# Attention scores by row block with the rows stationary, and every destination row through memory

## The diff under test

The scores are computed by block of 128 rows: the block of `h_t` is the stationary operand and `wa` (8 columns: source and destination of four heads) the moving one. The source scores so come out with rows on partitions and are copied once. The destination scores are copied, turned by one transpose behind the first hidden product, copied again and stored; all four heads are loaded back from memory, head 0 and 1 first. The spread of head 0, its three pieces, the helper constants and the six filler products ahead of `turn_h(2)` are gone, and `turn_h(3)` now stands behind the first scores call.

```diff
...
         WT = alias("w0_t", [P, HEADS, FK, FK, P], fp32, "dst_rows", 4 * 3 * N)
-        WAX = alias("wa_spread", [P, FK, 4, P], fp32, "dst_rows", 4 * N)
         HT = alias("h_t", [P, FK, N], fp32, "probs_hi")
-        SD = alias("src_dst_rows", [P, BANK], fp32, "probs_hi_t")
-        DS = alias("dst_split", [P, BANK], fp32, "adj_rows", 4 * N)
+        DC = alias("dst_columns", [P, HEADS, NB], fp32, "probs_hi_t")
+        DR = alias("dst_in_rows", [HEADS * NB, P], fp32, "probs_hi_t", 4 * UNITS)
         WS = alias("w0_split", [P, 2, FK, HEADS * F], fp16, "hidden_split")
...
         o = 0
-        AX = alias("a_columns", [P, 4, HEADS, FK], fp32, "h1_t", o)
-        o += 4 * 4 * HEADS * FK
+        AX = alias("a_columns", [P, 2, HEADS, FK], fp32, "h1_t", o)
+        o += 4 * 2 * HEADS * FK
+        WA = alias("wa", [P, FK, 2 * HEADS], fp32, "h1_t", o)
+        o += 4 * 2 * HEADS * FK
         AR = alias("a_rows", [2 * HEADS * FK, P], fp32, "h1_t", o)
...
         MAXT, MAXB = R[0:1, 0:P], R[:, BANK:BANK + 2]
-        WAP = R[:, 2 * BANK:2 * BANK + FK * 4 * HEADS].rearrange("p (k q h) -> p k q h", k=FK, q=4)
-        DSP, SRT = R[:, 2 * BANK:3 * BANK], R[:, 3 * BANK:4 * BANK]
+        WAP = R[:, 2 * BANK:2 * BANK + FK * 2 * HEADS].rearrange("p (k s h) -> p k s h", k=FK, s=2)
+        WARM = R[:, 3 * BANK:3 * BANK + P]
+        SC = R[:, 0:NB * 2 * HEADS].rearrange("p (b s h) -> p b s h", b=NB, s=2)
+        DCT = R[0:HEADS * NB, 3 * BANK:3 * BANK + P]
         AC = [(R if q < EARLY else Q)[:, q % EARLY * F:(q % EARLY + 1) * F] for q in range(NB)]
...
                 else:
-                    sp.wait_ge(dst0_spread, 1)
+                    sp.wait_ge(x_var_ready, 4)
                 sp.dma_start(X1[:, :], x[b * P:(b + 1) * P, :]).then_inc(xres_in, 16)
...
-                if ib == 1:
-                    sp.wait_ge(pieces_ready, 1)
-                else:
+                if past(ib, 2):
                     sp.wait_ge(logits_ready, 4 * ib - 4)
...
-            sp.wait_ge(sd_ready, 1)
-            for c in range(4):
-                sp.dma_start(dst_dram[:, BANK * c:BANK * (c + 1)], SD[32 * c:32 * c + HEADS, :])\
-                    .then_inc(dst_stored, 16)
-            sp.wait_ge(dst_stored, 64)
+            sp.wait_ge(dst_rows_ready, 1)
+            sp.dma_start(dst_dram.rearrange("h (b i) -> (h b) i", i=P), DR[:, :]).then_inc(dst_stored, 16)
+            sp.wait_ge(dst_stored, 16)
...
+            load_dst(0)
             load_dst(1)
+            load_adj(1, 1)
             sp.wait_ge(w_lo_ready, 2)
...
             load_dst(3)
-            load_dst(0)
-            load_adj(1, 1)
             transpose_hi(0, 0)
...
                 act.wait_ge(a_turned, 1)
-                for q in range(4):
-                    last = nc.scalar.activation(AX[:, q, :, :], AXP[:, :, 0 if q == 3 else 1, :], ACT.Copy)
-                last.then_inc(a_ready, 1)
+                nc.scalar.activation(AX.rearrange("p s h c -> p h s c"), AXP, ACT.Copy).then_inc(a_ready, 1)
...
             h_high(1)
-            act.wait_ge(sd_summed, 1)
-            nc.scalar.activation(SD[:, :], DSP, ACT.Copy).then_inc(sd_ready, 1)
+            act.wait_ge(scores_ready, 1)
+            nc.scalar.activation(DC.rearrange("p h b -> p b h"), SC[:, :, 1, :], ACT.Copy).then_inc(dst_columns_ready, 1)
+            nc.scalar.activation(src.rearrange("p (b h) -> p b h", h=HEADS), SC[:, :, 0, :], ACT.Copy)\
+                .then_inc(src_ready, 1)
+            act.wait_ge(dst_turned, 1)
+            nc.scalar.activation(DR[:, :], DCT, ACT.Copy).then_inc(dst_rows_ready, 1)
             h_high(2)
-            act.wait_ge(src_transposed, 1)
-            nc.scalar.activation(
-                src[:, :].rearrange("p (c q h) -> p c q h", c=4, h=HEADS),
-                SRT.rearrange("p (q c r) -> p c q r", q=4, c=4)[:, :, :, 3 * HEADS:4 * HEADS],
-                ACT.Copy).then_inc(src_ready, 1)
             h_high(3)
...
-                rows = D[:, h, :]
                 if u == 0:
                     act.wait_ge(src_ready, 1)
-                    act.wait_ge(dst0_spread, 1)
-                    rows = R[:, :]
-                if 1 <= u <= HEADS:
+                if u < HEADS:
                     act.wait_ge(dst_in[h], 16)
...
                     act.wait_ge(probs_lo_ready, u - HEADS + 1)
-                nc.scalar.activation(E[:, h, :], rows, ACT.Prelu, bias=src[:, u:u + 1],
+                nc.scalar.activation(E[:, h, :], D[:, h, :], ACT.Prelu, bias=src[:, u:u + 1],
                                      alpha=SLOPE).then_inc(leaky_ready, 1)
...
-            def scores(c):
-
-                pe.wait_ge(ht_ready, c + 1)
-                for k in range(FK):
-                    last = nc.tensor.matmul(DSP, WAX[:, k, c, :], HT[:, k, BANK * c:BANK * (c + 1)],
-                                            start=(c == 0 and k == 0), stop=(c == 3 and k == FK - 1))
-                if c == 3:
-                    last.then_inc(sd_summed, 1)
+            def scores(g):
+
+                pe.wait_ge(ht_ready, g + 1)
+                for b in range(4 * g, 4 * g + 4):
+                    for k in range(FK):
+                        last = nc.tensor.matmul(SC[:, b, :, :], HT[:, k, b * P:(b + 1) * P], WA[:, k, :],
+                                                start=(k == 0), stop=(k == FK - 1))
+                if g == 3:
+                    last.then_inc(scores_ready, 1)
...
                              start=True, stop=True).then_inc(w_max_spread, 1)
-            keep_warm(6)
             turn_h(2)
...
             scores(0)
+            turn_h(3)
             scores(1)
-            turn_h(3)
             scores(2)
...
-            def src_columns():
-
-                pe.wait_ge(sd_ready, 1)
-                for q in range(4):
-                    last = nc.tensor.transpose(SRT[:, P * q:P * (q + 1)], SD[:, P * q:P * (q + 1)], ident[:, :])
-                last.then_inc(src_transposed, 1)
-
-            def spread_dst0():
-
-                pe.wait_ge(pieces_ready, 1)
-                pe.wait_ge(src_ready, 1)
-                for c in range(4):
-                    rows = slice(32 * c, 32 * c + 3 * HEADS)
-                    last = nc.tensor.matmul(R[:, BANK * c:BANK * (c + 1)],
-                                            SEL[rows, 0:1].to_broadcast([3 * HEADS, P]), DP[rows, :],
-                                            start=True, stop=True)
-                last.then_inc(dst0_spread, 1)
+            def turn_dst():
+
+                pe.wait_ge(dst_columns_ready, 1)
+                nc.tensor.transpose(DCT, DC.rearrange("p h b -> p (h b)"), ident[:, :]).then_inc(dst_turned, 1)
...
                 if g == 0:
-                    src_columns()
-                if g == 2:
-                    spread_dst0()
+                    turn_dst()
             pe.wait_ge(hw_lo_ready, GROUPS)
...
                                                ALU.mult, ALU.subtract).then_inc(h_lo_ready, 1)
-
-            def pieces():
-
-                vec.wait_ge(sd_ready, 1)
-                rest = SD[:, :]
-                for late in (late1, late2):
-                    link(nc.vector.tensor_scalar(DP[:, :], rest, 1.0, None, ALU.mult))
-                    link(nc.vector.scalar_tensor_tensor(DS[:, :], DP[:, :], late[:, :], rest, ALU.mult, ALU.add))
-                    rest = DS[:, :]
-                nc.vector.tensor_scalar(DP[:, :], rest, 1.0, None, ALU.mult).then_inc(pieces_ready, 1)
...
             nc.vector.tensor_scalar(w_scale[:, :], MAXB[:, 1:2], W_SCALE, None, ALU.mult).then_inc(w_scale_ready, 1)
-            vec.wait_ge(wa_zeroed, 1)
             vec.wait_ge(wa_summed, 1)
-            for c in range(4):
-                last = nc.vector.tensor_copy(WAX[:, :, c, 32 * c:32 * c + 4 * HEADS],
-                                             WAP.rearrange("p k q h -> p k (q h)"))
-            last.then_inc(wa_ready, 1)
+            nc.vector.tensor_copy(WA[:, :, :], WAP.rearrange("p k s h -> p k (s h)")).then_inc(wa_ready, 1)
             x_norm(3)
...
             h_low(1)
-            pieces()
             vec.wait_ge(b1_in, 16)
...
```

More of the change, by code:

```diff
@@ L97, in gnn_kernel @@
         zero_row = place("row_zeros", [1, P], fp16)
-        SEL = place("pick_rows", [P, HEADS], bf16)
         small = place("small", [P, 44], fp32)
@@ L111, in gnn_kernel @@
         stat, mv = column(6), column(2)
-        late1, late2 = column(1), column(1)
         w_scale = column(1)
         w1_most, l2_inv, l2_scale, l2_out = column(1), column(1), column(1), column(1)
-        DP = alias("dst_pieces", [P, BANK], bf16, "x1")
         ONES = place("ones", [P, 2], bf16)
@@ L200, in gnn_kernel @@
         a_turned, a_ready, w_turned, wt_ready = sem("a_turned"), sem("a_ready"), sem("w_turned"), sem("wt_ready")
-        wa_summed, wa_zeroed, wa_ready = sem("wa_summed"), sem("wa_zeroed"), sem("wa_ready")
+        wa_summed, wa_ready = sem("wa_summed"), sem("wa_ready")
```

(5 more changed lines are left out.)

## What the kernel has to compute

```python
h = jnp.maximum(_layernorm(x, axis=-1), 0.0)          # x: 2048 x 256
ht = (h @ W).reshape(N, 4, 256).transpose(1, 0, 2)    # W: 256 x 1024
src = jnp.einsum('hnd,hd->hn', ht, a[:, :256, 0])
dst = jnp.einsum('hnd,hd->hn', ht, a[:, 256:, 0])
e = leaky_relu(src[:, :, None] + dst[:, None, :], 0.01) + adj[None]
x = x + jnp.einsum('hij,hjd->hid', softmax(e, -1), ht).mean(0)
h = jnp.maximum(_layernorm(x, axis=-1), 0.0)
x = x + (adj != 0) @ (h @ W1 + b1) / (adj != 0).sum(0)[:, None]
```

## The kernel as it stood

| what | value |
|---|---|
| time, median of 3 runs (lowest to highest) | 548.75 us (548.46 to 551.19) |
| the profiled execution: its time, its span | 545.96 us, 544.0 us |
| TensorE busy, granted clock over the span | 501.8 us (92%), 0.981 |
| VectorE busy, ScalarE busy | 433.9 us (80%), 417.4 us (77%) |
| chain that ended last, by engine | PE 31%, ACT 23%, DMA 20%, issue 13%, DVE 11% |
| hidden products L690: instructions, busy, mean | 192, 43.3 us, 380 ns |
| load of one head's destination rows (1 MB), median from issue to landing | 5.5 us |

### Its profile

The page is one execution under the profiler, slowest core; times in us unless marked ns, Lnnn a source line. Parts: engine busy times, 40 slices in busy tenths (PEclk is TensorE's granted clock), DMA queues, the critical chain, the costliest instruction groups (busy, mean ns, idle before and its releaser), DMA issues.

```text
span 544.0 us, 7950 instructions
## 1 busy us (share of the span) xinstructions
PE 501.8 (92%) x3050; PEld 311.3 (57%) x3050; DVE 433.9 (80%) x623; ACT 417.4 (77%) x336; POOL 46.9 (9%) x52
## 2 busy tenths in 40 slices
PE   6998889797979958999998999899998899999997
PEld 6843335464546534565564556565665466667786
DVE  7568879997987389899888999898899699865031
ACT  3478979997989569999898999899998999611000
POOL 3100000020201020202020102102020202000000
PEclk8899999899989988999999999999999999999999
DMA  8027437999999969999999999999999999995031
GB/s 307 33 80 310 88 67 138 222 197 229 212 217 185 227 113 232 206 235 201 228 191 239 185 230 219 214 222 223 224 197 228 200 223 198 188 201 166 1 108 49
DMA packets 283911, 101.10 MB, mean 186 GB/s; under 512 B 270657, under 2 KB 281041, under 8 KB 281313
## 3 DMA queue, kind: packets, MB, share of 16 engines
q1 hardware_dynamic: 283840, 100.59, 88.7%
q10 hardware_dynamic: 32, 0.01, 0.0%
HBM read 28.58 MB, written 4.10 MB: 60 GB/s over the span
## 4 chain that ended last, share of the span: by engine, by line
PE 31%; ACT 23%; DMA 20%; issue 13%; DVE 11%; SPq 1%; DVEq 0%; ACTq 0%
DMA probs_hi_t<-probs_hi 18%; PE ps_q L702 10%; ACT logits L505 9%; ACT logits L513 6%; ACT probs_hi L521 6%; PE ps_q L711 4%; DVE logits L993 4%; PE ps_q L745 4%; PE ps_leaky L745 3%; PE ps_q L690 3%; DVE probs_lo L1002 2%; PE ps_q L730 2%; PE ps_leaky L613 1%; PE ps_q L731 1%; DVE h_w_split L983 1%
## 5 line engine op out<-in xcount | busy, mean ns | idle before, releaser
L702 PE MATMUL ps_q<-h_w_split,probs_hi_t 128*128 128x512 f16 x1024 | 235.7, 384 | 23.8 <-DMA probs_hi_t<-probs_hi 22.3
L702 PEld LDWEIGHTS ps_q<-h_w_split,probs_hi_t 128*128 128x128 f16 x1024 | 99.6, 99 | 138.8 <-DMA probs_hi_t<-probs_hi 26.8
L1002 DVE SCALAR_TENSOR_TENSOR probs_lo<-logits,small,probs_hi 128x2048 f16<-128x2048 f32 x64 | 150.3, 2349 | 2.9 <-ACT probs_hi L521 1.7
L521 ACT ACTIVATE probs_hi<-logits,small 128x2048 f16<-128x2048 f32 x64 | 127.6, 1994 | 25.5 <-DMA probs_hi_t<-probs_hi 23.6
L993 DVE CUSTOM_DVE_ANT_0 logits<-logits,adj_rows 128x2048 f32<-128x2048 f32 x64 | 145.9, 2280 | 0.5 <-DMA adj_rows<-in_adj 0.4
L513 ACT ACTIVATE logits<-logits,small 128x2048 f32<-128x2048 f32 x64 | 127.7, 1995 | 13.9 <-DVE small L993 13.5
L711 PE MATMUL ps_q<-h_w_split,probs_lo_t 128*128 128x256 f16 x1024 | 124.0, 275 | 5.6 <-DMA probs_lo_t<-probs_lo 5.6
L505 ACT ACTIVATE logits<-dst_rows,src_bias 128x2048 f32<-128x2048 f32 x63 | 125.5, 1992 | 0.0
L711 PEld LDWEIGHTS ps_q<-h_w_split,probs_lo_t 128*128 128x128 f16 x1024 | 100.2, 99 | 32.5 <-DMA probs_lo_t<-probs_lo 6.6
L413 POOL TENSOR_SCALAR small<-small 128x1 f32<-128x1 f32 x16 | 29.8, 1865 | 381.2 <-DVE small L1029 381.2
L690 PE MATMUL ps_q<-w_split,h_split 128*128 128x512 f16 x192 | 43.3, 380 | 4.5 <-DVE h_w_split L983 4.4
(11 more groups left out here) (129 smaller groups left out, 307.7 us busy)
## 6 DMA issues: line engine op xcount, KB each, us to landing
adj_rows<-in_adj SPq DMA_DIRECT2D x16, 1024.0 KB, 6.3
dst_rows<-dst_scratch SPq DMA_DIRECT2D x4, 1024.0 KB, 5.5
x_all<-in_x SPq DMA_DIRECT2D x4, 512.0 KB, 6.6
x<-in_x SPq DMA_DIRECT2D x16, 128.0 KB, 2.8
out<-out_rows SPq DMA_DIRECT2D x16, 128.0 KB, 1.8
x_scratch<-x SPq DMA_DIRECT2D x15, 128.0 KB, 2.7
w_raw<-in_L_gnn_W SPq DMA_DIRECT2D x1, 1024.0 KB, 7.5
probs_hi_t<-probs_hi SPq DMA_TRANSPOSE x64, 4.8
```

What stands on the lines that cost most here:

```text
L521: nc.scalar.activation(PA[:, h % 2, :], E[:, h, :], ACT.Copy, scale=rinv[:, h:h + 1])\
L702: last = nc.tensor.matmul(ACC[parity][:, :], TA[:, e, b, :], H[:, h, b, :], start=(h == 0 and b == 0), stop=False)
L1002: nc.vector.scalar_tensor_tensor(PB[:, h % 2, :], E[:, h, :], rinv[:, h:h + 1], PA[:, h % 2, :], ALU.mult, ALU.subtract).then_inc(probs_lo ...
```

## Measured

Run time went up by 2.4%.

The kernel became slower: 563.72 us median of 4 runs (557.11 to 565.69) against 548.61 us (547.13 to 551.19); ratio 1.024, 95% interval 1.019 to 1.028. Timed again later beside the experiments it took 558.92 us (557.41 to 559.09) against 548.73 us, ratio 1.018 (1.012 to 1.024). The first profiled execution of the changed kernel, the slowest of its four at 565.69 us, fell in a slower state, and the first ratio leaves it out.

What follows compares the result with a forecast made beforehand. The start-up chain through TensorE (feature transposes, scores, first hidden products) was taken as the bound, with all later work hanging on it. 548.75 + 4.5 = 553.2 us; predicted 553.0 us, range 549.0 to 557.5.

Steps and rivals of the forecast that it cites:

- mechanism of the start-up: Start-up on TensorE: thin score passes keep the clock low, so scores and first hidden product come late; all moves by 4 to 5 us.
- only half of the thin passes at half clock: Start-up scores on TensorE: if half of 64 thin passes run at 0.23 us each, scores end about 2.5 to 3.5 us later.
- All at full clock: Start-up scores on TensorE: 64 thin passes take 7.5 us; with 2.3 us of fillers gone, scores end up to 1 us earlier.
- the waits behind the scores: Start-up: first hidden product at half clock adds 1.3 us; ScalarE waits behind it for transposed destination scores before its splits.
- the trip through memory: Start-up, head 0's destination scores stored and loaded back: ScalarE stands 2 us, VectorE sets the pace, 0.3 to 0.5 us counts.
- a delay in start-up: From the first hidden products on the chain is closed, so the start-up delay, 4.5 us in the sum, reaches the end almost whole.
- The fillers: Start-up on TensorE, ahead of the scores: dropping the six filler products saves 2.3 us.

## Afterwards

### Why the prediction was right and wrong

The forecast was 553.0 us (549.0 to 557.5), slower by over 0.5% with a chance of 0.68. The kernel is slower, at 563.7 us and, timed again, 558.9 us: both outside the range. The mechanism of the start-up was named; its size was not, and the growth behind the start-up was not foreseen.

**The main cause of the measured outcome**, shown for the start-up: turned round, the score products are 64 TensorE passes, each with a full weight load and 8 columns behind it, and while they run the granted clock is 0.50, 1.2 GHz. In the trace of 558.8 us they took 13.67 us, 0.214 us a pass, where the wide scores had taken 7.3 us. With the six fillers put back, the first sixteen met the full clock and took 0.116 us each, until the clock fell again. From that row all 64 at full clock would take 7.4 us, an estimate; so the clock, and not the number of passes, makes nearly all of the difference. With fillers ahead and a wide product put behind each thin one the clock stayed full, and with twice the products the scores took 12.0 us, less than the 13.67 us. With the wide scores kept and head 0 through memory, the kernel took 551.0 us; the changed kernel, with the thin scores and what comes with them, took 7.9 us more. Of the 10.2 us by which it is slower than the kernel before, the start-up accounts for 6.7 us in the trace. The other 3.5 us arise behind it, and their cause is open.

**The step that failed first: only half of the thin passes at half clock.** In the trace of the kernel before, the clock was full under 32 thin products that form `wa` and fell behind them. The prediction put a thin pass at 0.117 us, and at 0.23 us at half clock, and let half of the 64 run low, so that the scores would end 2.5 to 3.5 us later. All 64 ran low, in both traces of the changed kernel: they began at the low clock and it did not rise while they ran. In the faster trace the first hidden product started 4.6 us late. Counted from start to start, the scores took 13.4 instead of 7.0 us, +6.4; the last feature transposes, now at half clock, +0.9; the fillers gone, -2.2; and the transposes ahead of the scores -0.5, in sum +4.6. The price of a pass was nearly right (0.116 and 0.214 us).

Two of the forecast's sums do not come out of its own terms. Half of the passes low is 3.7 + 7.4 = 11.1 us; less the 7.0 us of the wide ones and 2.3 us of fillers, the scores end 1.8 us later, not 2.5 to 3.5. All at full clock is 7.5 us, and the scores end 1.8 us earlier, not "up to 1". The first slip made the forecast larger and so brought it nearer to what was measured, by luck.

The Trainium skill, page "TensorE: Matmul & The Clock Gate", Part 1, says that the default state is throttled and that activity releases the throttle. This case's traces agree for the kernel before: the clock came back behind fillers and transposes, as the wide scores began. A busy share of the profile is no sign of the full clock here, though: after the change TensorE was busy for 5.00 of 5.00 us at 0.50 from 29 to 34 us, on thin passes alone.

**Right in kind: the waits behind the scores.** ScalarE was said to wait for the transposed destination scores behind a first hidden product at half clock, which would add 1.3 us. It did wait, 2.45 us; that product took 2.72 instead of 1.46 us, and the time from the first hidden product to the first split grew from 4.0 to 6.1 us. So the start-up as a whole moved by 4.6 + 2.0 + 0.1 = 6.7 us (9.8 us in the slower trace), where "4 to 5 us" was forecast.

**Right in start-up: the trip through memory.** It was put at 0.3 to 0.5 us, since VectorE sets the pace while ScalarE stands 2 us. Head 0 through memory alone, in the kernel before, made ScalarE stand 2.44 us and moved the first attention product from 80.7 to 81.2 us. The whole kernel took 2.3 us more (ratio 1.004, 1.000 to 1.008), so about 1.8 us of it came behind the start-up; with an interval of 0.2 to 4.4 us for the whole, their size is open.

**The step that failed next: a delay in start-up "should reach the end almost whole", and nothing else.** It did reach the end: the kernel before, delayed by 30 more fillers and nothing else, took 557.7 us, 8.4 us more, and its traced execution, 9.1 us late at the first attention product, caught up nothing. But more came on top. With the measured 6.7 us in place of 4.5 the forecast would have been about 555.5 us, still inside its range; what took the kernel out of it arose behind the start-up, which the prediction put at nothing. TensorE has the same 2714 instructions there. Its windows from the first attention product to the end (us, busy us, granted clock, DMA share, GB/s) are, in this order, of the kernel before, the same again, head 0 through memory alone, the delay alone, and the changed kernel in its faster and its slower trace:

```profile
80.70:544.00 463.30, 431.44 (x2714) 0.99 0.96 192
80.70:545.80 465.10, 431.13 (x2714) 0.99 0.97 192
81.20:549.60 468.40, 434.45 (x2714) 0.98 0.96 190
89.80:558.00 468.20, 433.63 (x2714) 0.98 0.97 190
87.40:557.00 469.60, 432.84 (x2714) 0.99 0.96 190
90.50:563.90 473.40, 438.92 (x2714) 0.97 0.95 188
```

In the slower trace of the changed kernel 7.5 of the 10.1 us above the kernel before are TensorE busy for longer at a lower granted clock. In the faster one 1.4 us are busy time and the other 4.9 us idle time; its waits for the turned high halves of the probabilities add up to 27.2 us, against 22.3 and 24.5 us in the two traces before. The growth does not go with the delay: head 0 through memory, 0.5 us late, needed as long there as the kernel that was 9.1 us late. Nor does it need a low clock in start-up: the kernel with the wide product behind each thin one, with 0.985 over its span against 0.981 before, needed 469.1 us. Part of it may be chance, as both traces of before (545.96 and 547.80 us) are of executions below their medians; if all of its executions began their attention at 80.7 us, its range of 545.7 to 552.5 us would mean 463 to 470 us behind it, an estimate. By the medians 3.5 us are left, and no run shows what makes them.

**The fillers.** The prediction credited the change with the 2.3 us of the fillers that it drops. Putting all six back left the changed kernel at 558.9 us, so whether they are there shows in no total.

### What to carry to other kernels

Before turning a small product round so that the large operand is stationary, count passes and columns: the sum at full clock (7.5 against 7.0 us) said nothing here, and the clock under such passes decided. Look in the old trace for the nearest product of the new shape, and read the granted clock during it and right behind it; if it falls there, price the whole new block, and the first work behind it, at half clock. In this start-up, whose products release everything else, a wait of 2.4 us on an engine that did not set the pace cost 0.5 us, while a delay of the first product was paid at the end. And two traces are not enough to judge a long stage that varies by several us from run to run: compare medians before a growth there is put down to the change.

### What the runs showed of the hardware

- TensorE listed as busy without a gap for 10.25 us (48 passes of fp32 with 8 columns) had a granted clock of 0.50 all the while. With six fillers ahead and an fp16 product of 512 columns behind every two of such passes it was 1.00 from 25 to 35 us.
- A thin fp32 pass with its 128x128 weight load costs 0.116 us at 2.4 GHz and 0.214 us at 1.2 GHz. Its weight load, listed by itself, took 333 ns (median) in the changed kernel, at half clock, and 188 ns where the clock was full for most of the scores: the load goes with the clock.
- Where the clock falls is not the same in each execution. The 32 passes that form `wa` took 3.73 us in one trace of the changed kernel and 4.92 us in the other, with the first hidden product at 35.4 and 38.2 us.
- The same 2714 TensorE instructions behind the start-up were busy for 431.4 us at a mean granted clock of 0.99 and for 438.9 us at 0.97.
